# A graph layer's edge sort at 768 columns instead of 1024, with other places for h's tiles and the early steps

## What was changed

The large sort's rows become 768 columns wide, two halves of 384. A half is split at 192, 96, and so on down to 3 (seven halvings), and the groups of three are then sorted by three exchanges of 128 pairs with stride three. Six blocks are transposed instead of eight. Three tiles of h are computed ahead of the small sort's levels, and three or four in each half level, so that none are left behind it. ScalarE's first set of small-batch one-hots moves ahead of the loop over levels, and the others one level up; the early node rows are worked out one level earlier, and the early maxima begin after one step at 1.45 a step in place of after four steps at 1.6.

```diff
-W = 1 << LOGW
+W = 768
 HALF = W // 2
+HALVINGS = 7
+THREE = HALF >> HALVINGS
+ROW_STEPS = HALVINGS + 3
...
-E_FIRST_STEPS = 4
-E_PER_STEP = 1.6
+E_FIRST_STEPS = 1
+E_PER_STEP = 1.45
...
-TILES_TURNED = 2
-TILES_A_LEVEL = 5
+TILES_FIRST = 3
+TILES_TURNED = (3, 3, 3, 3, 3, 3, 4)
+TILES_BACK = (3, 3, 3, 4, 4, 4, 4)
...
-        E_HOT_AFTER = list(range(E_ROUNDS // E_HOT))
+        E_HOT_AFTER = [n - 1 for n in range(E_ROUNDS // E_HOT)]
...
             h_turn(pe, 0)
+            h_products(pe, range(TILES_FIRST))
             for k in range(E_LOG + 1, 2 * E_LOG + 1):
...
-            h_products(pe, range(E_LOG * TILES_A_LEVEL, NT))
...
-                if k == LOGN:
+                if k == LOGN - 1:
                     pe.wait_ge(s_consts, 32)
                     pe.wait_ge(s_e_cnt, 2)
...
+            e_one_hots(0)
             for k in range(LOGW + 1, LOGN + 1):
...
+            def sort_three(now, h, n):
+
+                one, two = (keys[b][:, half(h)].rearrange("p (a t) -> p t a", t=THREE) for b in (now, 1 - now))
+                if n == 0:
+                    exchange(one[:, 0, :], one[:, 2, :], two[:, 0, :], two[:, 2, :]).then_inc(s_run[h], 1)
+                elif n == 1:
+                    exchange(two[:, 0, :], one[:, 1, :], one[:, 0, :], two[:, 1, :]).then_inc(s_run[h], 1)
+                else:
+                    exchange(two[:, 1, :], two[:, 2, :], one[:, 1, :], one[:, 2, :]).then_inc(s_run[h], 1)
...
-                starts = list(range(LOGW - 3)) + [LOGW - 1]
-                if n_steps > LOGW + 2:
-                    starts += [LOGW + 2] + list(range(LOGW + 3, n_steps - 1))
+                starts = list(range(HALVINGS + 1)) + [ROW_STEPS]
+                if n_steps > ROW_STEPS + 3:
+                    starts += [ROW_STEPS + 3] + list(range(ROW_STEPS + 4, n_steps - 1))
...
-                    if k == LOGN:
+                    if k == LOGN - 1:
                         early_node_rows()
...
-                n_steps = k if k < LOGN else LOGW - 1
+                n_steps = ROW_STEPS + k - LOGW + 1 if k < LOGN else ROW_STEPS
```

More of the change, by code:

```diff
@@ L35 @@
 LOGW = 10
-W = 1 << LOGW
 LOGN = LOGW + 7
+W = 768
 HALF = W // 2
+HALVINGS = 7
+THREE = HALF >> HALVINGS
+ROW_STEPS = HALVINGS + 3
+BANK = 512
 DST_BITS = 13
@@ L90, in build @@
 def build(nc, x, src, dst, fc_w, fc_b, wm, consts, out):
-    assert NP * NT == NODES and AHEAD >= 2 and NP * EC == EDGES and M_USED <= W * 3 // 4 and E_EDGES == P * E_ROUNDS
+    assert NP * NT == NODES and AHEAD >= 2 and NP * EC == EDGES and M_USED < W and THREE == 3 and E_EDGES == P * E_ROUNDS
     ctx = ExitStack()
@@ L189, in build @@
         agg = [ring[:, s * HG:(s + 1) * HG, :] for s in range(2)]
-        tp = ps("tp", [P, W])
-        bp = ps("bp", [P, W])
+        tp = ps("tp", [P, 2 * BANK])
+        bp = ps("bp", [P, 2 * BANK])
         xt_ps = ps("xt_ps", [P, 2, 512])
@@ L196, in build @@
         cnt_ps = tp[:, 0:NT]
-        off_ps = tp[:, HALF:HALF + 1]
+        off_ps = tp[:, BANK:BANK + 1]
         z_ps = bp[:, 0:D]
-        wrow_ps = bp[:, HALF:HALF + P]
+        wrow_ps = bp[:, BANK:BANK + P]
         iota_ps = bp[:, D:D + P]
@@ L205, in build @@
         e_off_ps = mm_ps[:, 1, 0:1]
-        y_ps = [mm_ps[:, 0, 0:D], mm_ps[:, 1, 0:D], bp[:, 0:D], bp[:, HALF:HALF + D], tp[:, 0:D]]
+        y_ps = [mm_ps[:, 0, 0:D], mm_ps[:, 1, 0:D], bp[:, 0:D], bp[:, BANK:BANK + D], tp[:, 0:D]]
         ident = cst[:, C_ID:C_ID + P]
@@ L332, in build @@
         e_hot_i = hot_i[:, :, :, :].rearrange("p a b c -> p (a b) c")[:, 0:E_HOT, :]
-        E_HOT_AFTER = list(range(E_ROUNDS // E_HOT))
+        E_HOT_AFTER = [n - 1 for n in range(E_ROUNDS // E_HOT)]
         E_COUNT_AFTER = [n + 1 for n in E_HOT_AFTER]
         E_DECODED = 13
-        run_end = {LOGW: LOGW - 1}
-        held = {LOGW: LOGW * (LOGW + 1) // 2 % 2}
+        run_end = {LOGW: ROW_STEPS}
+        held = {LOGW: (PARTED - SETUP - 1 + HALVINGS) % 2}
         for k in range(LOGW + 1, LOGN + 1):
-            run_end[k] = run_end[k - 1] + k
-            held[k] = (held[k - 1] + k) % 2
+            run_end[k] = run_end[k - 1] + k - LOGW + 1 + ROW_STEPS
+            held[k] = (held[k - 1] + k - LOGW + 1 + HALVINGS) % 2
         def turned_end(k):
@@ L349, in turned_back, with in_bank, bank @@
         def turned_back(b):
-            return tp[:, HALF + (b - 2) * P:HALF + (b - 1) * P] if b in (2, 3) else bp[:, b * P:(b + 1) * P]
+            return tp[:, BANK:BANK + P] if b == 2 else in_bank(bp, b)
+        def in_bank(out, b):
+            a = b // 3 * BANK + b % 3 * P
+            return out[:, a:a + P]
+        def bank(out, h):
+            return out[:, h * BANK:h * BANK + HALF]
         def half(h):
@@ L591, in tiles_turned @@
         def tiles_turned(k):
-            a = TILES_A_LEVEL * (k - E_LOG - 1)
-            return range(a, a + TILES_TURNED)
+            n = k - E_LOG - 1
+            a = TILES_FIRST + sum(TILES_TURNED[:n]) + sum(TILES_BACK[:n])
+            return range(a, a + TILES_TURNED[n])
         def tiles_back(k):
-            a = TILES_A_LEVEL * (k - E_LOG - 1)
-            return range(a + TILES_TURNED, a + TILES_A_LEVEL)
+            a = tiles_turned(k).stop
+            return range(a, a + TILES_BACK[k - E_LOG - 1])
         def level_base(k, per_level):
@@ L618, in _ @@
                 h_products(pe, tiles_back(k))
-            h_products(pe, range(E_LOG * TILES_A_LEVEL, NT))
+            assert tiles_back(2 * E_LOG).stop == NT
             for k in range(LOGW + 1, LOGN + 1):
[L623 to L627, removed]
+                for n, b in enumerate((3, 4, 5, 0, 1, 2)):
+                    if b % 3 != 1:
+                        pe.wait_ge(s_signed, level_base(k, 4) + n // 3 * 2 + b % 3 // 2 + 1)
+                    ins = pe.transpose(in_bank(tp, b), signed[:, b * P:(b + 1) * P], ident)
+                    if b % 3 == 2:
                         ins.then_inc(s_tr, 1)
-                for b in (4, 5, 6, 7, 0, 1, 2, 3):
-                    if b == 4:
+                for b in (3, 4, 5, 0, 1, 2):
+                    if b == 3:
                         pe.wait_ge(s_run[1], turned_end(k))
@@ L637, in _ @@
                     ins = pe.transpose(turned_back(b), keys[turned_held(k)][:, b * P:(b + 1) * P], ident)
-                    if b in (7, 1, 3):
+                    if b in (5, 1, 2):
                         ins.then_inc(s_tr, 1)
@@ L772, in _ @@
             copy_turned(act, s_xt_t, s_xt_c, 0, 0)
+            h_evacuate(act, range(TILES_FIRST))
             for k in range(E_LOG + 1, 2 * E_LOG + 1):
@@ L782, in _ @@
                 h_evacuate(act, tiles_back(k))
-            h_evacuate(act, range(E_LOG * TILES_A_LEVEL, NT))
             def e_one_hots(c):
@@ L803, in _ @@
                     act.wait_ge(s_run[h], run_end[k - 1])
-                    for q in (2 * h, 2 * h + 1):
-                        cols = slice(q * W // 4, (q + 1) * W // 4)
+                    for cols in (slice(h * HALF, h * HALF + 2 * P), slice(h * HALF + 2 * P, h * HALF + HALF)):
                         act.mul(signed[:, cols], keys[held[k - 1]][:, cols],
@@ L810, in _ @@
                     act.copy(upper[:, h * HALF // 2:(h + 1) * HALF // 2].rearrange("p (a d) -> p a d", d=1 << (k - LOGW - 1)),
-                             pairs(tp[:, half(h)], 1 << (k - LOGW - 1))[1]).then_inc(s_up, 1)
+                             pairs(bank(tp, h), 1 << (k - LOGW - 1))[1]).then_inc(s_up, 1)
                 act.wait_ge(s_tr, level_base(k, 5) + 3)
-                act.copy(upper_half, bp[:, half(1)]).then_inc(s_up, 1)
+                act.copy(upper_half, bank(bp, 1)).then_inc(s_up, 1)
                 if k - LOGW - 1 in E_HOT_AFTER:
@@ L966, in lane_step @@
                 dve.wait_ge(s_sort, steps)
-                if lane_e == lane_k - 1:
+                if lane_k == LOGW:
+                    now, out = keys[cur], keys[1 - cur]
+                    cut = HALF - 2 * P
+                    dve.tensor_copy(out.rearrange("p (a b) -> p a b", a=2)[:, :, 0:cut], now.rearrange("p (a b) -> p a b", a=2)[:, :, 0:cut])
+                    exchange(now[:, cut:HALF], now[:, BANK:W][:, ::-1], out[:, cut:HALF], out[:, BANK:W]).then_inc(s_sort, 1)
+                elif lane_e == LOGW - 2:
+                    dve.tensor_copy(keys[1 - cur][:, BANK:W], keys[cur][:, BANK:W])
+                    d = 1 << lane_e
+                    low, high = pairs(keys[cur][:, 0:BANK], d)
+                    out_low, out_high = pairs(keys[1 - cur][:, 0:BANK], d)
+                    exchange(low, high[:, :, ::-1], out_low, out_high[:, :, ::-1]).then_inc(s_sort, 1)
+                elif lane_e == lane_k - 1:
                     d = 1 << lane_e
@@ L972, in lane_step @@
                 else:
-                    cols = slice(0, max(used(1 << lane_e), W * 3 // 4 if lane_k == LOGW - 1 else 0))
+                    cols = slice(0, max(used(1 << lane_e), W if lane_k == LOGW - 1 else 0))
```

(32 more changed lines are left out.)

## What the kernel has to compute

```python
# x: 6250 x 256, src and dst: 100000 edges, fc_w: 256 x 256, weights_matrix: 512 x 256
neighbors = x[dst]
h = relu(neighbors @ fc_w + fc_b)
aggregated = segment_max(h, src, num_segments=6250)
aggregated = maximum(aggregated, 0.0)
y = concatenate([x, aggregated], axis=1) @ weights_matrix
out = layernorm(x + y)
```

## Baseline

| what | value |
|---|---|
| median of three runs | 1292.07 us (1291.56 to 1293.05) |
| profiled execution, its time | 1291.8 us |
| profiled execution, its span | 1290.0 us |
| VectorE busy | 818.7 us (63%) |
| GpSimd busy | 875.0 us (68%) |
| TensorE busy | 337.1 us (26%) |
| ScalarE busy | 244.9 us (19%) |
| gathers of the main loop (L526) | 660, 635.8 us busy, 963 ns each |
| gathers of the small batch (L502) | 125, 135.7 us busy, 1085 ns each |
| early maxima (L1071) | 125, 60.6 us busy, 485 ns each |
| VectorE's wait for the first early rows | 7.7 us, once |
| exchanges (L901 and L902) | 2 x 329 on rows in SBUF alone, 123.3 and 121.9 us busy |

### Its profile

How to read it: one execution, slowest core, us unless ns; L and a number is a source line. 1 busy time by engine, 2 the same in 40 slices (tenths; PEclk the granted TensorE clock), 3 DMA queues, 4 the chain that set the end, 5 groups by cost and what they waited for, 6 DMA issues and landing times. The chain is left out here.

```text
span 1290.0 us, 10637 instructions
## 1 busy us (share of the span) xinstructions
PE 337.1 (26%) x1872; PEld 229.9 (18%) x1872; DVE 818.7 (63%) x1925; ACT 244.9 (19%) x729; POOL 875.0 (68%) x902
## 2 busy tenths in 40 slices
PE   4782111113302212211211221221121121122396
PEld 3561111111201101101110110110110111011264
DVE  7977999999324554555555555455555555547497
ACT  3442876611100000000000000000000000000166
POOL 0005777743777777777777777777777777777773
PEclk9996555555655555555555555555555555555699
DMA  8424555542456666666666667666666666666555
GB/s 214 141 67 126 198 178 189 179 168 76 145 156 212 201 227 207 216 217 206 220 210 214 221 200 228 208 212 220 205 221 212 213 219 203 221 212 204 165 180 179
DMA packets 86007, 248.07 MB, mean 192 GB/s; under 512 B 19319, under 2 KB 27233, under 8 KB 85982
## 3 DMA queue, kind: packets, MB, share of 16 engines
q0 software_dynamic: 42592, 116.32, 32.0%
q1 hardware_dynamic: 43076, 131.09, 27.8%
q10 hardware_dynamic: 314, 0.40, 0.1%
HBM read 131.19 MB, written 116.55 MB: 192 GB/s over the span
## 5 line engine op out<-in xcount | busy, mean ns | idle before, releaser
L526 POOL DMA_INDIRECT ring<-h_rows,nbr_now x660 | 635.8, 963 | 201.0 <-issue 195.2
L1261 DVE SCALAR_TENSOR_TENSOR runmax<-runmax,same_now,ring 128x256 f32<-128x256 f32 x660 | 321.3, 487 | 399.8 <-DMA ring<-h_rows,nbr_now 382.4
L689 PE MATMUL tp<-hot_i,hot_p 128*128 128x50 bf16 x660 | 35.5, 219 | 587.7 <-DVE hot_i L1238 587.7
L502 POOL DMA_INDIRECT ring<-h_rows,e_sorted x125 | 135.7, 1085 | 56.5 <-issue 37.2
L689 PEld LDWEIGHTS tp<-hot_i,hot_p 128*128 128x128 bf16 x660 | 29.6, 119 | 618.3 <-DVE hot_i L1238 618.3
L901 DVE TENSOR_TENSOR base<-base 128x256 f32<-128x256 f32 (+8 forms) x329 | 123.3, 375 | 4.9
L902 DVE TENSOR_TENSOR base<-base 128x256 f32<-128x256 f32 (+8 forms) x329 | 121.9, 370 | 0.0
L577 ACT COPY xt<-xt_ps 128x250 f32<-128x250 f32 x150 | 55.1, 367 | 327.1 <-PE xt_ps L551 283.1
L666 PE MATMUL mm_ps<-w_cat,xt 128*125 128x256 f32 x200 | 102.0, 663 | 23.0 <-ACT xt L577 23.0
L1236 DVE TENSOR_TENSOR hot_p<-bp,node_p 128x1920 bf16<-128x1920 f32 x44 | 94.7, 2153 | 4.4 <-issue 3.6
L819 ACT COPY nbr_now<-nbr 128x15 int32 (+1 forms) x44 | 8.9, 203 | 448.6 <-DVE runmax L1261 435.0
(11 more groups left out here) (167 smaller groups left out, 529.1 us busy)
## 6 DMA issues: line engine op xcount, KB each, us to landing
running_max<-runmax SPq DMA_DIRECT2D x132, 512.0 KB
running_max<-runmax SPq DMA_DIRECT2D x44, 384.0 KB, 3.3
early_running_max<-runmax SPq DMA_DIRECT2D x24, 640.0 KB, 3.5
ring<-h_rows,nbr_now POOLq DMA_INDIRECT x660, 3.1
x_again<-in_x SPq DMA_DIRECT2D x50, 125.0 KB
agg<-in_x SPq DMA_DIRECT2D x10, 560.0 KB
out_y<-base SPq DMA_DIRECT2D x10, 560.0 KB
h_rows<-runmax SPq DMA_DIRECT2D x9, 560.0 KB
```

The lines of the kernel that those rows point to most:

```text
L502: pool.indirect_dma_start(ring[:, r % E_SLOTS, :], None, h_dram[0:NODES, :], bass.IndirectOffsetOnAxis(ap=e_nbr[:, r:r + 1], axis=0)).then ...
L526: pool.indirect_dma_start(ring[:, h * HR + r, :], None, h_dram, bass.IndirectOffsetOnAxis(ap=nbr_now[:, h, r:r + 1], axis=0)).then_inc(s_r ...
L689: ins = pe.matmul(cnt_ps, hot_p[:, h, r, :], hot_i[:, h, r, :], start=False, stop=False, skip_group_check=True)
L1261: dve.scalar_tensor_tensor(out=runmax[:, slot, :], in0=runmax[:, slot - 1 if slot else 2 * HR - 1, :], scalar=same_now[:, h, r:r + 1], in1 ...
```

## A guess before measuring

The prediction took the main loop's beginning as the bound, set by the last stored early maximum once node rows move up: stored near 282 us, 26 us before 308.9 us, so 1292 - 26 = 1266 us, range 1256 to 1278 us.

## Measured

New time over old: 0.9842, so faster.

The changed kernel took 1271.97 us (median; 1270.69 to 1272.82) against 1292.32 us for the kernel before: ratio 0.9842, 95% interval 0.9825 to 0.9859, or 20 us less. The profiled execution took 1272.68 us, with a span of 1270.8 us.

What follows compares the result with a forecast made beforehand.

Steps and rivals of the forecast that it cites:

- The main loop only shifts, and what counts is when the 42 early-result gathers ahead of it begin: GpSimd's main loop: 660 gathers, one every 1.27 us from 362.6 to 1198.2 us, not shortened; only its beginning moves.
- The early results begin near 282 us, 26 us sooner, once the node rows no longer come last: GpSimd before the loop: last early maximum stored near 282 us, 26 us before 308.9 us; node rows moved up one level.
- 278 us were forecast without a sum: VectorE's early maxima: end near 278 us, with 7.7 us of idling freed but some 2 us a level waiting for ScalarE.
- 95 us: GpSimd's early gathers: start from about 95 us, as the 18.7 us wait for h's rows nearly goes; end near 268 us.
- The early results then run back to back: GpSimd's 42 early-result gathers run back to back, so the loop passes on the 26 us.
- The sort ends 23 us sooner: VectorE's large sort: 14 us from row parts, 7 us from 28 steps between transposes, 2 us from turns back.
- priced at 0.205 us like any of 128 columns: VectorE's large sort: each level's row part includes 3 x 4 x 0.205 us and falls from 12.1 to 10.0 us.
- put at 2 us a level for the maxima: VectorE during the early maxima: waits some 2 us a level for ScalarE's one-hots.
- The tiles cost the small sort 4 us: Early (small) sort: a third tile of h ahead of each back transpose costs it some 4 us.
- Slower, if the strided operations take twice as long and the tiles cost over 10 us: Slower case: strided three-sort operations doubled (96 x 0.2 = 19 us), early sort loses over 10 us; about 1296 us, chance 0.03.

## Review

### Why the prediction was right, and 6 us too low

The forecast was 1266 us with a range of 1256 to 1278 us; 1272 us was measured.

- *The main loop only shifts, and what counts is when the 42 early-result gathers ahead of it begin.* Right: the loop lasted 836.6 us against 835.6 us, its beginning moved by 20.4 us, the profiled span by 19.2 us and the median time by 20 us.
- *The early results begin near 282 us, 26 us sooner, once the node rows no longer come last.* Right: 281.5 us. The last of the early maxima came at 278.7 us, where 278 us were forecast without a sum, and the gathers of the small batch began at 91.6 us and not 95 us.
- *The early results then run back to back.* This step failed, and it is worth the whole error of 6 us. One of them took 8.75 us, and the way to the loop 60.7 us instead of 53.7 us. A one-column memset between the steps of the sort's last level took it away: 53.9 us, and 1261.95 us for the whole, 10.0 us less, of which 6.8 us are that gather. With a one-column minimum of two inputs in its place, four gathers were caught, and each ended 0.90 to 0.91 us after the next such minimum began. So a gather that reads its list from SBUF had been held by a row of 30 exchange operations without a gap until the row ended. The Trainium skill (SBUF — State Buffer, section Who interferes with whom) says that a VectorE instruction with two SBUF inputs contends with a GpSimd instruction that reads SBUF, and its summary that the second to issue blocks until the first finishes. The held gather fits that pair, since the row's operations have both inputs in SBUF. But the hold lasted over many instructions, not over one, and the eleven early results before it, among operations of the same kind, took 0.94 to 1.06 us.
- *The sort ends 23 us sooner.* Too much: the start of its last operation moved by 18.0 us, from 321.2 to 303.2 us. The operations on groups of three, priced at 0.205 us like any of 128 columns, start 0.24 us apart: 96 x 0.035 = 3.4 us. VectorE's waits for ScalarE's one-hots, put at 2 us a level for the maxima but left out of the 23 us, came to 7.6 us in all; the 7.7 us that it had waited for the first early rows, left out as well, were saved; the small sort ended 2.3 us later. Together that is 23 - 3.4 - 7.6 + 7.7 - 2.3 = 17.4 us, near the 18.0 us measured.
- *The tiles cost the small sort 4 us.* It ended 2.3 us later in this pair. Over all the profiled executions it ended at 82.3 to 83.3 us in the three with the old order of tiles and at 83.0 to 85.6 us in the five with the new: 1.6 us on average.
- *Slower, if the strided operations take twice as long and the tiles cost over 10 us.* Neither happened: 0.24 us for 0.21 us, and 2.3 us.

The main cause of the 20 us is thus that the early results begin 27 us sooner (281.5 against 308.9 us), of which the held gather took 7 us back; and no single part of the change brings that. With the memsets as breaks, the narrower sort alone took 1284.33 us, 5 us less than the kernel before; everything but the narrower sort 1287.14 us, 4 us less; and all together 1261.95 us, 30 us less. Taken out of that one at a time, the narrower sort costs 25 us, the order of h's tiles 12 us, and the place of the node rows 12 us. The pace of the early maxima was not set anew for any of these, so they are upper bounds rather than prices: with 1024 columns the sort has 100 steps and not 108, and 1.45 maxima a step made the last maximum come some 11 us later than 1.6 a step would have (an estimate). The early results wait for the later of two things, the node rows and the stored maxima, and the maxima need both h's rows early and VectorE's steps short; whichever part is missing ends that wait late.

### What to carry to other kernels

Where a stage begins at the later of several events, price each event by itself and expect the parts of a change to be worth little one by one; test a part by taking it out of the whole as well as by putting it in alone. When GpSimd issues gathers on the critical path beside a long row of VectorE exchanges without a gap, look at the largest duration of the gathers, not at the median: it was 8.75 us beside a median of 0.95 us. One-column operations between the steps, 0.06 us each, lengthened the sort's last level by 0.1 us (10.28 against 10.16 us from the start of its first operation to that of its last) and gave 7 us back. And when a part is taken out, set what was tuned to it anew, or the part is charged with that too.

### What the runs showed of the hardware

- A gather that began at 295.61 us was held until VectorE's row of exchanges ended with the operation at 303.21 us; it ended 1.15 us after that operation began. Earlier in the same trace 15 gathers of the small batch took 1.44 to 2.25 us. Each of them ended 1.17 to 1.18 us after the start of the last exchange operation of its row, and 0.90 to 0.91 us after the start of the running maximum that followed, an operation of 256 columns that has two inputs in SBUF as well. The kernel before had seven such gathers (1.76 to 2.67 us), but none in its last level, where the gathers beside 256-column exchanges took 0.95 to 1.04 us. What decides whether a gather is caught stays open.
- In the kernel after, exchange operations that take every third of 384 columns, 128 in all, start 0.24 us apart; in the kernel before, those that take every second of 256 start 0.21 us apart.
